# Row maximum ahead of the normalisation on VectorE, value transposes behind the transposed scores on TensorE

### What is the reference?

```python
q = (query @ Wq.T + bq)...; k = (key @ Wk.T + bk)...; v = (value @ Wv.T + bv)...   # 16 heads of 8
scores = einsum('bhtd,bhsd->bhts', q, k) * scale + attn_mask
scores = scores + spatial_bias + directional_bias       # the same tensor twice
probs = softmax(scores, axis=-1)
out = einsum('bhts,bhsd->bhtd', probs, v)
x = x + tanh(g_xattn) * (out @ Wo.T + bo)
x = x + tanh(g_ffn) * ffn(layernorm(x))                 # expert = argmax(logits)
```

### What was edited?

In the step of VectorE the row maximum of pair n-2 is issued right after the bias addition, ahead of the reciprocal and the multiplication for pair n-4. In the step of TensorE the two transposes of `o` for pair n-4 are issued behind the sixteen matmuls of the transposed scores of pair n-3. The waits go with the operations.

```diff
                 def normalise_and_maximum():
+                    p = n - 2
+                    if live(p):
+                        b = (par - 2) % 2
+                        wait(dve, "score_set", p + 1)
+                        wait(dve, "maxparts_set", p - 1)
+                        v.tensor_reduce(negmax[:, b], score[:, b], AX.X, ALU.max, negate=True).then_inc(s("max_set"), 1)
                     p = n - 4
                     if live(p):
...
                         v.tensor_tensor(attn[:, b]...).then_inc(s("attn_set"), 1)
-                    p = n - 2
-                    if live(p):
-                        b = (par - 2) % 2
-                        wait(dve, "score_set", p + 1)
-                        wait(dve, "maxparts_set", p - 1)
-                        v.tensor_reduce(negmax[:, b], score[:, b], AX.X, ALU.max, negate=True).then_inc(s("max_set"), 1)
...
-                p = n - 4
-                if live(p):
-                    b = (par - 4) % 2
-                    wait(pe, "oU_set", p + 1)
-                    wait(pe, "kblk_set", capped(n, NP))
-                    wait(pe, "attn_set", p)
-                    for g in range(2):
-                        last = tr(o_ps[:, g * P:(g + 1) * P], oU[:, b, g * P:(g + 1) * P], ident[:])
-                    last.then_inc(s("o_done"), 1)
                 p = n - 3
                 if live(p):
...
                     last.then_inc(s("shift_done"), 1)
+                p = n - 4
+                if live(p):
+                    b = (par - 4) % 2
+                    wait(pe, "oU_set", p + 1)
+                    wait(pe, "kblk_set", capped(n, NP))
+                    wait(pe, "attn_set", p)
+                    for g in range(2):
+                        last = tr(o_ps[:, g * P:(g + 1) * P], oU[:, b, g * P:(g + 1) * P], ident[:])
+                    last.then_inc(s("o_done"), 1)
```

### Where does the old version spend its time?

How to read it: one execution, slowest core, us unless ns; L and a number is a source line. 1 busy time by engine, 2 the same in 40 slices (tenths; PEclk the granted TensorE clock), 3 DMA queues, 4 the chain that set the end, 5 groups by cost and what they waited for, 6 DMA issues and landing times.

```text
span 331.7 us, 11573 instructions
## 1 busy us (share of the span) xinstructions
PE 297.2 (90%) x3635; PEld 232.1 (70%) x3635; DVE 268.9 (81%) x848; ACT 189.4 (57%) x615; POOL 211.7 (64%) x352
## 2 busy tenths in 40 slices
PE   1689797999999999999999999787699999999990
PEld 0445465778777777777777776666589999998980
DVE  6458899899999999999999999788567777777750
ACT  0635354777787878777787775664244444444420
POOL 7538435668888788888888878566214444444442
PEclk9999787999999999999999999995779999999997
DMA  5998755696889786976758572000312222222200
GB/s 150 170 154 228 109 105 104 106 167 122 155 164 174 147 167 141 176 132 121 121 102 139 86 128 39 17 19 28 101 52 62 72 64 65 65 60 73 59 17 0
DMA packets 89417, 34.50 MB, mean 104 GB/s; under 512 B 70600, under 2 KB 86362, under 8 KB 89360
## 3 DMA queue, kind: packets, MB, share of 16 engines
q1 hardware_dynamic: 85152, 28.43, 46.8%
q0 software_dynamic: 2336, 4.47, 4.7%
q10 hardware_dynamic: 1872, 0.87, 1.1%
HBM read 28.80 MB, written 5.41 MB: 103 GB/s over the span
## 4 chain that ended last, share of the span: by engine, by line
PE 77%; DVE 8%; POOL 6%; issue 4%; DMA 1%; POOLq 1%; ACT 1%; SPq 0%; DVEq 0%
PE bank L1366 13%; PE score_ps L1115 11%; PE scoreT_ps L1183 8%; PE bank L1124 5%; PE bank L1234 4%; PE scoreT_ps L1185 4%; PE bank L1169 2%; PE bank L1240 2%; PE bank L1235 2%; PE bank L1201 2%; PE bank L1139 2%; PE bank L1155 2%; PE bank L1364 2%; PE scoreT_ps L1351 2%; DVE score L830 1%
## 5 line engine op out<-in xcount | busy, mean ns | idle before, releaser
L481 POOL TENSOR_TENSOR bias_m<-bias_in,ffn_tiles 128x1024 f32<-128x1024 f32 x32 | 75.6, 2363 | 5.9 <-DMA bias_in<-in_fside_Bx16xSxS_dram 5.2
L522 POOL DMA_INDIRECT out_dram<-ffn_tiles,tile_in x39 | 37.9, 972 | 52.5 <-DVE ffn_tiles L1078 50.0
L1115 PE MATMUL score_ps<-kblk,qT 32*64 32x256 f32 x512 | 46.0, 431 | 6.4 <-DVE score L830 5.8
L1183 PE MATMUL scoreT_ps<-ident,score 128*128 128x128 f32 x256 | 48.9, 285 | 0.4 <-issue 0.4
L1185 PE MATMUL scoreT_ps<-maxT,pick 128*128 128x128 bf16 x256 | 46.5, 222 | 0.0
L1366 PE MATMUL bank<-w2T,ffn_tiles 128*128 x312 | 45.5, 289 | 0.0
L470 POOL DMA_INDIRECT routed_rows<-row_out,dest x32 | 33.1, 1034 | 18.1 <-issue 14.0
L626 ACT ACTIVATE probT<-scoreT_ps 128x1024 f32<-128x1024 f32 x32 | 32.8, 1024 | 17.2 <-PE scoreT_ps L1185 17.2
L1183 PEld LDWEIGHTS scoreT_ps<-ident,score 128*128 128x128 f32 x256 | 36.7, 144 | 4.6 <-issue 0.7
L1366 PEld LDWEIGHTS bank<-w2T,ffn_tiles 128*128 128x128 f32 x312 | 38.1, 192 | 2.7
L830 DVE SCALAR_TENSOR_TENSOR score<-bias_m,score_ps 128x1024 f32<-128x1024 f32 x32 | 38.7, 1208 | 0.1
(11 more groups left out here) (214 smaller groups left out, 798.8 us busy)
## 6 DMA issues: line engine op xcount, KB each, us to landing
bias_in<-in_fside_Bx16xSxS_dram SPq DMA_DIRECT2D x64, 256.0 KB, 4.6
tile_in<-routed_rows SPq DMA_DIRECT2D x39, 68.0 KB, 1.9
ctx_in<-in_ctx_dram SPq DMA_DIRECT2D x32, 64.0 KB, 4.3
w1raw<-in_L_ffn_W_dram SPq DMA_DIRECT2D x8, 256.0 KB, 4.2
w2raw<-in_L_ffn_W_dram SPq DMA_DIRECT2D x8, 256.0 KB, 4.0
out_dram<-ffn_tiles,tile_in POOLq DMA_INDIRECT x39, 2.3
x_all<-in_x_dram SPq DMA_DIRECT2D x2, 256.0 KB, 5.0
ffn_tiles<-in_mask_BxS_bf_dram ACTq DMA_DIRECT2D x1, 512.0 KB, 5.7
```

What stands on the lines that cost most here:

```text
L481: nc.gpsimd.tensor_tensor(bias_m[:, b], bias_in[:, b], masks[:, p:p + 1, :].to_broadcast([P, H, T]), ALU.add).then_inc(s("bias_masked"), 1)
L522: nc.gpsimd.indirect_dma_start(out=out_rows, out_offset=bass.IndirectOffsetOnAxis(ap=tile_in[:, buf, W_ID:W_ID + 1].bitcast(U32), axis=0), ...
L1115: last = mm(score_ps[tok, odd, G * low:G * low + G, :], qT[r, b, tok], kblk[r, b, :, tok], start=True, stop=True)
L1183: mm(o, score[:, b, 2 * r:2 * r + 2, :].rearrange("p h s -> p (h s)"), ident[:], is_transpose=True, start=True, stop=False, skip_group_che ...
```

### How fast was the old version?

| | before |
|---|---|
| median of 3 runs | 331.0 us (330.18 to 332.11) |
| profiled execution, its own time | 333.29 us |
| span in the profile | 331.7 us |
| TensorE matmul busy | 297.2 us (90%) |
| VectorE busy | 268.9 us (81%) |
| GpSimd busy | 211.7 us (64%) |
| ScalarE busy | 189.4 us (57%) |
| L830 VectorE, bias added to scores | 1208 ns x32 |
| L853 VectorE, row maximum | 1209 ns x32 |
| L481 GpSimd, mask added to bias | 2363 ns x32 |

### What did the forecast say?

It took GpSimd as the engine without slack, with VectorE and TensorE also close to full. It expected the added 0.12 us per step to vanish and no change that counts: 330.6 us, range 328.0 to 333.4; no explicit sum is given.

### Faster or slower?

The edit cost 1.3% of the run time.

The changed kernel took 335.26 us (median of 4 runs, 334.74 to 336.24) against 331.14 us before (4 runs, 330.18 to 332.11): a ratio of 1.0128, 95% interval 1.0088 to 1.0168. In the later runs beside the experiments the kernel before had medians of 331.98 us (19 runs) and 331.78 us (13 runs), so the loss is between 3.3 and 4.1 us.

A forecast was written before the change was run, and what follows sets the result against it.

The forecast's parts named there:

- Part of that comes back as a new wait: On TensorE, moved value transposes no longer fill the time while ScalarE copies the maxima; some waiting returns, no size given.
- a gain of up to 2 us: On TensorE, the wait ahead of the value transposes can go: at most 1.1 us of 105, about 2 over all steps.
- GpSimd sets the pace: Mid attention loop, GpSimd shows no slack: the same 0.57 us wait ahead of the scatter in 17 of 18 steps.
- VectorE's later start: VectorE's sequence grows 0.12 us per step, but this should vanish in the "ranked" operation's stall behind GpSimd's mask addition.
- The strongest way to the other side: Key projection waits for the later normalisation, 0.12 us landing in each of some 30 steps: 334.5 us; slower given 0.22.

### Why was the prediction wrong?

**The main cause.** The change made the kernel 1.3% slower, 335.26 us against 331.14, because the two value transposes left a wait in which they were free. TensorE transposes the row maxima, ScalarE copies them, and TensorE waits for the copy before it transposes the scores and subtracts the maxima; from the start of TensorE's transpose of `h`, the last operation ahead of that place, to the first transposed score it is 0.34 us with the value transposes in between and 0.34 us without. Behind the transposed scores they lengthen TensorE's own step by 0.17 us, from 5.74 to 5.91 us; where GpSimd had held the kernel before at 5.84, the loss is 0.07. Two extra, unused transposes at that place in the kernel before gave 336.18 us, the changed kernel 335.26; with two of the eight score transposes of a step put into the empty wait the changed kernel took 332.43 us, against 331.78 for the kernel before beside it.

**"Part of that comes back as a new wait": the step that failed.** The prediction saw that the transposes had filled the time of ScalarE's copy, but put no number to it, and set against it a gain of up to 2 us from the wait ahead of them that would go. The filling was whole, not partial: before, the transposes take 0.23 us from their start to that of the next operation (92.29 to 92.52 us), and without them TensorE waited just that long. At the new place they take 0.23 us again, of which 0.17 stayed in the step: the output projection of the attention, which follows, goes on after 0.22 us and not after 0.28. The rows for this stood in the trace of before: the copy's end (92.38 us), the weight load of the first score 0.11 us behind it, and the starts to either side of the transposes. Nor was there a gain to set against it. The six waits of 1.1 us that it was read from lie between 132 and 186 us, where GpSimd held TensorE already; between 62 and 126 us, where TensorE set the pace of its own steps, the view of waits has none.

**GpSimd sets the pace: half right, and no cover.** The prediction took GpSimd for the engine without slack. GpSimd needs 5.84 us a step, also where TensorE takes 5.74 or, with the wait filled, 5.65; that floor held the second half of the loop before, and it also held the changed kernel with the wait filled, where TensorE by itself had taken 5.65 us until then. But TensorE was only 0.10 us below it in the first half, at 5.74. A cost of 0.17 us put TensorE at 5.91, above GpSimd, so it then set the pace in both halves. The row that the prediction went by, GpSimd's constant wait of 0.57 us ahead of the scatter of finished rows, does not tell who sets the pace: in the changed kernel it is still 0.58 us a step (10.5 us in 18). The step times of the two engines, which the prediction did not set side by side, would have shown that slack of 0.10 against a cost of 0.17. The Trainium skill, "Perfetto Trace Analysis", section "Optimization Strategy", says that the most contended engine of a kernel can change over its time. The trace of the kernel before agrees, inside one loop: TensorE at 5.74 us a step, then GpSimd at 5.84.

**VectorE's later start costs nothing: right by itself.** The prediction put the later start at 0.12 us and let it vanish in a stall. With the row maximum moved alone, TensorE left in its old order, the kernel took 332.52 us, a ratio of 1.0027 with an interval of 0.9997 to 1.0058. The small "ranked" operation of VectorE took 0.66 us in place of 0.79 and ended with GpSimd's mask addition as before, so 0.13 us of delay went into a stall that was there anyway. The Trainium skill, "SBUF — State Buffer", section "SBUF: two separate sides", states that a VectorE operation with both inputs in SBUF and a GpSimd operation that reads SBUF lock each other out for a whole instruction. The trace agrees: "ranked" ended at 166.62 us, the mask addition at 166.59. In the changed kernel itself this stall was gone: there VectorE waits for the value transposes, and "ranked" takes 0.2 us and ends 0.4 to 0.5 us behind the mask addition in most steps.

**The strongest way to the other side: the right sign by the wrong mechanism.** As its way to a slower kernel the prediction named a key projection that waits for the later normalisation, 334.5 us; that this lies near the measured 335.26 is luck. The move of the maximum, which makes the normalisation late, shows no such loss by itself. In the changed kernel the view of waits has no wait of the key projection for it between 60 and 205 us, and with the wait filled it has one, 0.3 us.

**What stays open.** The two traces differ by 2.35 us over 26 steps, the medians by 3.3 to 4.1. The profiled execution of before was a long one (333.29 us), and its granted clock was lower between 40 and 60 us (a mean of 0.82 against 0.95 after), ahead of those 26 steps. How the rest divides over the other executions, no trace shows.

### What carries over to other kernels?

Work that stands between a producer and the wait for its copy is free as long as the wait lasts; before moving it, compare the start of the operation behind the wait with the end of the copy, and put other ready work in its place. In a software pipeline, take the step time of each engine (from one start of a line to its next) at several places of the loop, and set the cost of a move against the distance to the slowest engine: here 0.17 us against 0.10. A free change on one engine is no licence for its partner: run apart, the move of the maximum gave a ratio of 1.0027 and that of the transposes 1.0158.

### What did the runs show that was not expected?

TensorE ran ahead of GpSimd for about 12 steps at 5.74 against 5.84 us before it was held, so an engine with the longer step need not show as the bound in the first half of a loop. With the wait filled TensorE's step fell to 5.65 us, 0.09 below that of before, and the kernel gained nothing: it met GpSimd's 5.84 us five steps sooner, at about 103 us in place of 132. And the wait for the copied maxima stood in the view of waits mostly as "issue" (4.7 of 5.7 us), so that name does not mean that nothing was waited for.
